# An adapter's row gather issued earlier, and a fourth slot for raw weights, in a two-adapter linear layer

### What is the reference?

```python
# layer 0: x0 = x + (x B0^T) A0^T * 1.0        (A0, B0 picked by itok_B_4_50, 64 adapters)
Bx = jnp.einsum('bni,bri->bnr', x, B_req)
x = x + jnp.einsum('bnr,bor->bno', Bx, A_req) * SCALING
# layer 1: out = x0 + x0 W^T + bias + scale * (x0 a1^T) b1^T   (a1, b1, scale by itok_B_1_7, 8 adapters)
base = jnp.einsum('bsi,oi->bso', x, weight) + bias
low = jnp.einsum('bsi,bri->bsr', x, a_sel)
x = x + base + scale[:, None, None] * jnp.einsum('bsr,bor->bso', low, b_sel)
```

### Which lines change?

The load of the ids for the up rows goes ahead of the first wait of the load queue, its two small VectorE instructions go behind `rest_A0(0)`, and the gather of the up rows follows the two gathers of the down rows at once, without the wait for the second weight. `round_up1` and `rest_up1` stand ahead of the passes of weight 5 instead of behind them. A fourth raw slot `raw_s4` lies in the place of operand `xs4`; chunk j is loaded after weight j - 4 is split, no longer j - 3. The first two late operands, which lie in the same place, wait for weight 12. `cross_term(1)` and the z1 passes of the second half move behind the next products. In strip 0 one VectorE pass of S4 goes ahead of a sum; the third group of late weights is loaded chunk by chunk; in strip 1 `seed_u3` and `sum_g` go ahead of the passes of B22.

```diff
-RAW = 3
+RAW = 4
-        w_raw, _ = sb("w_raw", [P, RAW, KQ, P])
+        w_raw, _ = sb("w_raw", [P, RAW - 1, KQ, P])
+        raw_s4 = at("raw_s4", xs4_at + 4 * 3 * KQ * P, [P, KQ, P])
+        raws = [w_raw[:, i] for i in range(RAW - 1)] + [raw_s4]
...
+            def load_quads_2():
+                for i, n in ((1, T3), (3, T4), (0, T1), (2, B22)):
+                    sp.wait_ge(t_ready, late_nth(0, n) + 1)
+                    load_quad(2, i)
...
             load_x(0, 1)
+            sp.dma_start(ids_up1[:].rearrange("p a b -> p (a b)"), ids_in[HALF:P]).then_inc(ids_up1_landed, 16)
             sp.wait_ge(gather_issued, 1)
             load_x(0, 2)
             load_x(0, 3)
             load_raw(1)
             load_raw(2)
-            sp.dma_start(ids_up1[:].rearrange("p a b -> p (a b)"), ids_in[HALF:P]).then_inc(ids_up1_landed, 16)
             load_raw(3)
...
                 if n < 2:
+                    act.wait_ge(w_ready, 12)
...
             nc.scalar.copy(xs1[:, :, :, H:HX], xa11[:, :, :, H:HX].bitcast(F32)).then_inc(A0_s1_copied, 1)
+            round_up1()
             round_w(5)
-            round_up1()
             save_p1(2)
...
             round_w(13)
-            round_z1(1)
...
             round_g(2)
+            round_z1(1)
             stage_c11(1)
...
                 save_p5(s)
+                if s == 1:
+                    seed_u3(s)
                 if more:
                     round_t(s + 1, B22)
-                seed_u3(s)
+                if s > 1:
+                    seed_u3(s)
...
             rest_A0(0)
-            for u in range(1, UNITS):
-                rest_a11(u)
-            rest_down(0)
-            rest_down(1)
-            rest_w(1)
             dve.wait_ge(ids_up1_landed, 16)
...
+            for u in range(1, UNITS):
+                rest_a11(u)
+            rest_down(0)
+            rest_down(1)
+            rest_w(1)
             rest_A0(1)
...
             rest_a12(3)
+            rest_up1()
             rest_w(5)
-            rest_up1()
             rest_w(6)
...
+            rest_s(S4, 1)
             sum_t(1, 0)
-            rest_s(S4, 1)
...
                                     ).then_inc(a1_landed, 16)
+            pool.wait_ge(rows_up1_ready, 1)
+            pool.indirect_dma_start(up_raw[HALF:P], None, up_in,
+                                    bass.IndirectOffsetOnAxis(ap=rows_up1[:, 1:2], axis=0)
+                                    ).then_inc(up1_landed, 16)
             for j in range(1, len(EARLY)):
...
-                if j == RAW:
-                    pool.wait_ge(rows_up1_ready, 1)
-                    pool.wait_ge(w_ready, 2)
-                    pool.indirect_dma_start(up_raw[HALF:P], None, up_in,
-                                            bass.IndirectOffsetOnAxis(ap=rows_up1[:, 1:2], axis=0)
-                                            ).then_inc(up1_landed, 16)
...
             early(10)
-            cross_term(1)
             turn_g(1)
...
             early(11)
+            cross_term(1)
             turn_g(2)
```

More of the change, by code:

```diff
@@ L236, in ring, with early_raw @@
             return (j - 1) % RAW
+        raws = [w_raw[:, i] for i in range(RAW - 1)] + [raw_s4]
+        def early_raw(j):
+            return raws[ring(j)]
         def early_slot(j):
-            return w_ops[:, ring(j)]
+            return w_ops[:, (j - 1) % OPS]
         def early_bank(j):
@@ L308, in load_raw @@
                     sp.wait_ge(w_ready, j - RAW)
-                sp.dma_start(w_raw[:, ring(j)], w_t[early_chunk(j)]).then_inc(raw_landed[ring(j)], 16)
+                sp.dma_start(early_raw(j)[:], w_t[early_chunk(j)]).then_inc(raw_landed[ring(j)], 16)
             def load_quad(s, i):
@@ L386, in _ @@
             load_quads(1)
-            for i in range(STAGE, STRIPS - 1):
-                store_c11(i)
-            load_quads(2)
+            store_c11(STAGE)
+            store_c11(STAGE + 1)
+            load_quads_2()
+            store_c11(STAGE + 2)
             store_c11(STRIPS - 1)
@@ L429, in round_w @@
                     act.wait_ge(product_done, j - OPS + 1)
-                nc.scalar.copy(early_slot(j)[:, 0], w_raw[:, ring(j)]).then_inc(w_rounded, 1)
+                nc.scalar.copy(early_slot(j)[:, 0], early_raw(j)[:]).then_inc(w_rounded, 1)
             def round_A0(half):
@@ L704, in rest_w @@
                 dve.wait_ge(w_rounded, j)
-                rest(early_slot(j)[:, 1], w_raw[:, ring(j)], early_slot(j)[:, 0], w_ready)
+                rest(early_slot(j)[:, 1], early_raw(j)[:], early_slot(j)[:, 0], w_ready)
             def rest_A0(half):
@@ L805, in sum_t @@
                     if 0 < s < 3:
-                        dve.wait_ge(w_ready, len(EARLY) - 1)
+                        dve.wait_ge(w_ready, 12 + (2, 1)[s - 1])
                 if i == 3:
@@ L886, in _ @@
             rest_w(13)
-            rest_z1(1)
             rest_g(1)
@@ L893, in _ @@
             rest_g(2)
+            rest_z1(1)
             sum_s(S1, 0)
@@ L945, in _ @@
                     sum_t(s + 1, 2)
+                if s == 1:
+                    sum_g(s)
+                if more:
                     rest_t(s + 1, B22)
-                sum_g(s)
+                if s > 1:
+                    sum_g(s)
                 if more:
@@ L973, in _ @@
                     s = EARLY[j][1]
-                    at_ = w_raw[:, ring(j), 2 * s % KQ]
+                    at_ = early_raw(j)[:, 2 * s % KQ]
                     raw_wait(pool, j)
                     nc.gpsimd.tensor_tensor(at_, at_, ident[:], ALU.add).then_inc(diagonal_added, 1)
-                if j == RAW:
-                    pool.wait_ge(rows_up1_ready, 1)
-                    pool.wait_ge(w_ready, 2)
-                    pool.indirect_dma_start(up_raw[HALF:P], None, up_in,
-                                            bass.IndirectOffsetOnAxis(ap=rows_up1[:, 1:2], axis=0)
-                                            ).then_inc(up1_landed, 16)
             for s in range(STRIPS):
```

### What does the profiler show before the change?

How to read it: one execution, slowest core, us unless ns; L and a number is a source line. 1 busy time by engine, 2 the same in 40 slices (tenths; PEclk the granted TensorE clock), 3 DMA queues, 4 the chain that set the end, 5 groups by cost and what they waited for, 6 DMA issues and landing times. The chain is left out here.

```text
span 215.6 us, 3771 instructions; the slowest of 8 cores (211.8 to 215.6 us)
## 1 busy us (share of the span) xinstructions
PE 202.2 (94%) x1512; PEld 193.1 (90%) x1512; DVE 150.0 (70%) x181; ACT 102.4 (47%) x165; POOL 24.6 (11%) x33
## 2 busy tenths in 40 slices
PE   7999996099999999989998999999999999999994
PEld 5789996099998999979997999999999999999994
DVE  1448343987967997986889797885976967956102
ACT  2458326447544596727536364462452542632110
POOL 4013300042100000300104003003002002000000
PEclk9999999559999999999999999999999999999999
DMA  3995999653995000958349058193292391100102
GB/s 81 279 311 146 297 199 347 185 186 99 293 298 213 24 27 24 262 200 277 139 96 336 34 173 292 21 315 132 44 329 94 75 343 67 53 3 24 49 3 73
DMA packets 16465, 34.73 MB, mean 161 GB/s; under 512 B 1952, under 2 KB 10144, under 8 KB 16384
## 3 DMA queue, kind: packets, MB, share of 16 engines
q1 hardware_dynamic: 16240, 33.58, 49.5%
q0 software_dynamic: 208, 0.92, 1.7%
HBM read 30.29 MB, written 4.19 MB: 160 GB/s over the span
## 5 line engine op out<-in xcount | busy, mean ns | idle before, releaser
L993 PE MATMUL bank<-xa,w_ops 128*128 128x272 f32 (+1 forms) x152 | 45.5, 299 | 1.0 <-ACT bank L548 1.0
L997 PE MATMUL bank<-xa,w_ops 128*128 128x272 f32 (+1 forms) x152 | 44.6, 294 | 0.0
L995 PE MATMUL bank<-xa,w_ops 128*128 128x272 f32 (+1 forms) x152 | 44.6, 293 | 0.0
L993 PE MATMUL bank<-xs,w_ops 128*128 128x272 f32 (+1 forms) x112 | 32.5, 290 | 0.6 <-DVE xs L681 0.6
L997 PE MATMUL bank<-xs,w_ops 128*128 128x272 f32 (+1 forms) x112 | 32.0, 286 | 0.0
L995 PE MATMUL bank<-xs,w_ops 128*128 128x272 f32 (+1 forms) x112 | 32.0, 286 | 0.0
L993 PEld LDWEIGHTS bank<-xa,w_ops 128*128 128x128 f32 x152 | 29.7, 196 | 2.2 <-DVE w_ops L681 1.2
L995 PEld LDWEIGHTS bank<-xa,w_ops 128*128 128x128 f32 x152 | 29.9, 197 | 0.0
L997 PEld LDWEIGHTS bank<-xa,w_ops 128*128 128x128 f32 x152 | 29.6, 195 | 0.0
L681 DVE TENSOR_TENSOR w_ops<-w_raw,w_ops 128x1024 fp32r<-128x1024 f32 x18 | 21.9, 1222 | 9.7 <-ACT w_ops L430 8.5
L987 POOL TENSOR_TENSOR quads<-quads,ident 128x128 f32<-128x128 f32 x16 | 13.4, 844 | 115.7 <-DMA quads<-w_t 115.7
(11 more groups left out here) (125 smaller groups left out, 450.7 us busy)
## 6 DMA issues: line engine op xcount, KB each, us to landing
quads<-w_t SPq DMA_DIRECT2D x32, 512.0 KB, 7.3
w_raw<-w_t SPq DMA_DIRECT2D x15, 512.0 KB, 6.9
x_raw<-x_t SPq DMA_DIRECT2D x16, 256.0 KB, 8.0
out_t<-stage SPq DMA_DIRECT2D x32, 128.0 KB, 6.5
first_raw<-w_t SPq DMA_DIRECT2D x1, 512.0 KB, 5.4
ids<-ids_in SPq DMA_DIRECT2D x1, 4.5 KB, 1.9
adp<-ba_in,rows POOLq DMA_INDIRECT x1, 6.6
adp<-a_in,rows POOLq DMA_INDIRECT x1, 9.0
```

The lines of the kernel that those rows point to most:

```text
L993: nc.tensor.matmul(bank_[:, at_], op[:, 0, k], x_op[:, k, 0, at_], start=fresh and k == 0, stop=False, skip_group_check=not fresh)
L995: nc.tensor.matmul(bank_[:, at_], op[:, 0, k], x_op[:, k, 1, at_], start=False, stop=False, skip_group_check=not fresh)
L997: return nc.tensor.matmul(bank_[:, at_], op[:, 1, k], x_op[:, k, 0, at_], start=False, stop=stop and k == KQ - 1, skip_group_check=not fresh)
```

### How fast was the old version?

| what | value |
|---|---|
| time, median of 3 runs | 217.62 us (217.43 to 218.5) |
| the profiled execution: time; span of its slowest core (core 3) | 217.38 us; 215.6 us |
| spans of the other cores | 211.8 to 214.4 us |
| busy of core 3: TensorE / VectorE / ScalarE / GpSimd | 202.2 / 150.0 / 102.4 / 24.6 us |
| mean granted TensorE clock, core 3 / the other cores | 0.976 / 0.983 to 0.990 |
| `early(5)` ends, `early(6)` begins (core 3) | 35.8 us, 43.3 us |
| gather of the up rows: issue begins; from issue to landing | 21.08 us; 12.9 us |
| `ids_up1` load: issue begins; from issue to landing | 6.84 us; 9.9 us |

### What happened to the run time?

The edit saved 3.0% of the run time.

The changed kernel takes 212.21 us, median of 4 runs, against 217.97 us for the kernel before in the same comparison: ratio 0.970, 95% interval 0.9641 to 0.9758, so faster by about 3%. The other runs of the changed kernel, one of them in the ratio alone, took 210.61, 210.67, 212.13 and 212.29 us, and their median is 211.40 us. The profiled execution took 210.61 us, its slowest core (now core 6) spans 208.8 us. Core 3, whose rows stand ahead of the prediction, went from 215.6 to 207.7 us, core 4 from 214.4 to 207.9 us.

The account below looks back on a forecast made before the run. TensorE bounds the kernel nearly everywhere; with core 3 gaining about 5.4 + 2.4 us, the slowest core ends near 208 us instead of 215.6, plus 1.8 us between span and time: 209.7 us, range 207.3 to 213.5 us.

Parts of the forecast that it names:

- The stand and the clock: TensorE behind `early(5)`: core 3 gains about 5.4 us of stand and 2.4 us of half clock, core 4 about 4.2 + 1.6.
- a stand of 1.5 us is too short to cost the clock: Behind `early(5)`: the copy ends near 37.5 us and TensorE's remaining wait of about 1.5 us leaves its clock unreduced.
- what held the copy: ScalarE and VectorE idle 3.54 and 4.32 us for up rows, pass over them, then reach weights 6, 7; copy at 42.63 us.
- The gain of 1.0 us in strip 1: Wait at L548 loses most of its 1.0 us, since `seed_u3(1)` no longer stands behind a pass.
- The fourth slot: A fourth raw slot lets weights come a product earlier but buys no time of its own.
- The way to the other side: Gather and extra loads crowd opening loads, VectorE can't follow from 67 to 84 us: about 219 us; chance of slower 0.04.
- VectorE follows: Behind the stand VectorE has idle time enough to follow the earlier TensorE; no size given.
- a forecast of 0.4 us: Passes over the up rows, 2.00 and 2.34 us, push weight 5 to about 33.0 us, 0.4 us late.

### Why was the prediction right, and where its steps missed?

**The main cause.** The kernel became faster because the gather of adapter 1's up rows is issued at 11 us in place of 21 us. With that move alone (the ids load and the two small instructions that the gather needs moved along), three raw slots and every pass in its old place, the kernel took 210.72 us, ratio 0.969 to the kernel before; the whole change took 212.21 us, ratio 0.970. TensorE's stand behind the sixth product, in which it waits for VectorE's copy, shrank on core 3 from 7.1 us to 1.2 us with the gather alone moved and to 0.8 us with the whole change, and the stretch of half clock behind it went away. The forecast was 209.7 us within 207.3 to 213.5 us, so the direction and the time held.

**The stand and the clock: right, nearly to the size.** The forecast was that core 3's stand behind the sixth product ends 5.4 us earlier and 2.4 us of half clock vanish; it ended 5.67 us earlier, and the rest of the span became 2.23 us shorter. For core 4 the forecast was 4.2 and 1.6 us; measured were 4.26 us (41.54 to 37.28) and 2.24 us. The clock is a cost of its own: in a run of the kernel before with matmuls on zeros put into the stand, core 5, left with a wait of 0.3 us, kept 1.00 and needed 170.0 us from the stand's end to the end of its span; core 3, left with 4.3 us, fell to 0.50 and needed 172.2 us. The Trainium skill ("TensorE: Matmul & The Clock Gate", Part 1: The HAM clock gate) says that the idle state is the throttled one, 1.2 GHz, and that sustained activity releases it; the trace agrees, with 0.50 granted behind the 7.1 us stand and 1.00 behind the 0.8 us one on the same core.

**That a stand of 1.5 us is too short to cost the clock: not safe.** The changed kernel didn't put it to the test: on every core of it the stand was 0.8 to 1.1 us and the mean clock 0.998 or more. But with the gather alone moved, core 7 stood 1.7 us, was granted 0.77 and 0.81 in the eight microseconds from 36 us on, and needed 172.1 us from the end of the stand (208.7 - 36.63), where core 0, with a stand of 0.7 us, needed 170.2 us (207.6 - 37.38). A stand of this length doesn't always cost it: with the two passes over the up rows moved and the gather left late, core 2 also stood 1.7 us and kept 1.00.

**The step that missed: what held the copy.** The prediction put the late copy down to the two ordered lists alone: ScalarE and VectorE wait for the rows, pass over them, and only then come to weights 6 and 7. That is a part of it. With the two passes moved behind the copy and the gather left late, the kernel took 214.49 us, ratio 0.985: about half the gain, with stands of up to 4.5 us left. In the place of the up rows ScalarE then waited for the loads of weights 5, 6 and 7 (1.91, 3.62 and 1.27 us on core 1), while the gather's half megabyte was in flight among them. The kernel before shows it on two cores that the prediction didn't read: on cores 0 and 7 ScalarE waited 4.07 and 3.41 us for weight 5 and not at all for the up rows, and TensorE stood 4.4 us.

Averaged over the eight cores, the matmuls behind the copy began at 41.2 us before, at 38.2 us with the passes alone moved and at 36.9 us with the gather alone moved, and took 172.5, 172.3 and 170.6 us from there to the end of the span. So clearing the lists won 3.0 of the 4.3 us by which the copy came earlier. The remaining 1.3 us go, by these waits, with the loads, and the 1.7 us behind it with the half clock that stands of up to 4.5 us still cost and with a later wait that the moved passes brought on three cores; no run separates these shares. When the gather was issued behind weight 6 instead (on another chip), weight 7 was rounded at 30.4 to 33.3 us over the cores, against 32.6 to 37.2 us, and now weight 9 was waited for, 5.05 us on core 1.

Issued at 11 us the gather uses the hole that the loads leave at 16 to 20 us: on core 3 the DMA share there rose from 0.36 to 1.04 in the changed kernel and to 0.99 with the gather alone moved. That from 28 to 32 us the always-busy engines of core 3 moved 285 in place of 186 GB/s is not the gather's place alone: with only that moved they were 0.95 busy and moved 207 GB/s. The Trainium skill ("DMA: Bandwidth & Descriptors", Issuing engines are not separate DMA queues) says that transfers started by different engines run on the same 16 DMA engines and interleave; the trace agrees, as a gather of GpSimd changed the landing of SyncE's loads: with that gather alone moved, weight 5 was rounded at 26.4 to 27.6 us over the cores, in the kernel before at 25.1 to 31.9 us. The early gather ends both waits at once, so the sum came out although its account was incomplete; to that extent the number was luck.

**The gain of 1.0 us in strip 1: missed.** The prediction took most of the 1.0 us at the wait for `seed_u3` as gained, as its pass no longer stands ahead of it. That wait fell to 0.3 us or nothing, but TensorE then stood 0.5 to 0.8 us (0.8 us at 113.95 us on core 3) before the rank side of that strip, on rows of `up` that VectorE had not yet split. VectorE itself had waited 1.27 us for ScalarE to round these rows, and ScalarE's rounding stood behind a pass that had waited 2.47 us for a sum of VectorE. Net the two waits together fell by 0.5 us at most, on some cores by nothing. The term was read from one wait, without following what ScalarE and VectorE owe next. The forecast of 208 us comes out without it (215.6 - 5.4 - 2.4 = 207.8 us for core 3), so its loss doesn't show in the time.

**The fourth slot: right.** Forecast was that it buys nothing of its own. Alone it took 218.18 us (ratio 1.003, 0.999 to 1.0068); the change without it took 211.87 us (0.972), inside the change's interval.

**The opening loads pay, but within the slack.** The way to the other side was that the early gather crowds the first loads. It does: weight 3 was rounded at 21.2 to 23.0 us over the cores, before at 17.7 to 19.6 us. Its product begins near 24.5 us, and TensorE waited there for at most 0.71 us (core 4).

**VectorE follows: right.** On core 3 TensorE has no recorded wait between 38 and 86 us after the change, though VectorE is busy 9.17 of 10 us from 60 to 70 us. The weight behind the moved passes was up to 0.9 us late (core 6), and on core 3 not at all, against a forecast of 0.4 us.

**The time above the forecast.** The median of 212.21 us lies 2.5 us above the forecast, but it counts one run of 225.76 us; the four runs of 210.61 to 212.29 us have a median of 211.40 us, 1.7 us above it. The profiled execution and one other, of 210.61 and 210.67 us, ended their slowest core at 208.8 and 208.9 us, where 208 us was forecast. The two of 212.29 and 212.13 us ended theirs at 210.5 us, with a mean clock of 0.992, and at 210.3 us, with 1.000. There is no trace of these two, so what spread them stays open.

### What carries over to other kernels?

An engine that waits for a transfer holds everything behind it in its list, so issue a transfer that nothing needs yet where the DMA engines have a hole, and not where the list happens to come to it. Moving only the consumer out of the way shows what is left: the transfer's bytes delay the loads that they share the engines with. Read every core: what the slowest core waits for need not be what the others wait for. And a saving read from a single wait counts only once the next thing that the releasing engines owe is followed too: of the 1.0 us at one wait, 0.8 us came back at the next.

### What was not expected of the hardware?

The gather of the up rows took much the same time from issue to landing wherever it was put (over the eight cores 10.4 to 12.9 us before, 11.0 to 12.7 us after, 11.0 to 14.1 us at its latest place; with the fourth slot alone, at its old place, 8.0 to 13.8 us), so in these runs its place decided whom it slowed and hardly how long it took. And one of the chips granted TensorE 0.81 over long stretches (core 0 from 30 to 40 us, with the gather latest), with the kernel before at 221.93 us there, against medians of 217.36 and 217.97 us on others.
